# The second pass of a cross attention in units of 4, 4 and 6 key pairs instead of 6 and 8

## The diff under test

The second pass works in units of 4, 4 and 6 pairs, which take banks 0 and 1, 2 and 3, and 4 to 6. There are three exponentials, of 1024, 1024 and 1536 columns, and three score units in a period, where there were two of 1536 and 2048 columns; the areas for the exponentials are six. A period still covers 14 pairs, and the matmuls, their operands and the order of the pairs are the same. In a unit of 4 each half of the rows writes its own bank.

```diff
--- before.py
+++ after.py
@@ -27,12 +27,13 @@
 NG = H // 2
 PIECES = 4
 
-UP = (6, 8)
+UP = (4, 4, 6)
+NU = len(UP)
 ORDER = [(t, a) for m in range(DC) for t in range(T) for a in range(m * PR // DC, (m + 1) * PR // DC)]
-GROUPS = [ORDER[g + w * UP[0]:g + UP[0] + w * UP[1]] for g in range(0, T * PR, sum(UP)) for w in range(2)]
+GROUPS = [ORDER[g + sum(UP[:w]):g + sum(UP[:w + 1])] for g in range(0, T * PR, sum(UP)) for w in range(NU)]
 UNITS = len(GROUPS)
 HU = UNITS // DC
-SLOTS_P = 4
+SLOTS_P = 2 * NU
 WHOLE = 2
 RAW = PR // 2
 
@@ -101,7 +102,7 @@
 
         middle = sb("middle", [P, 4 * 8 * Q])
         mask_all = middle[:, 0:SK // 4].bitcast(i32)
-        probs = [area[:, n * UP[0] * 2 * Q:(UP[0] + n * UP[1]) * 2 * Q] for area in (middle, late) for n in range(2)]
+        probs = [area[:, sum(UP[:n]) * 2 * Q:sum(UP[:n + 1]) * 2 * Q] for area in (middle, late) for n in range(NU)]
         v_in = sb("v_in", [P, 2 * T * H * VW])
         v_ring = v_in[:, :].rearrange("p (b t h w) -> p b t h w", b=2, t=T, h=H)
         w_kv = v_in[:, 2 * PR * Q:2 * PR * Q + 2 * DC * D]
@@ -152,7 +153,7 @@
         ps_a = enter(nc.psum_tensor("ps_a", [P, 7, 512], f32))
         ps_k = enter(nc.psum_tensor("ps_k", [P, 512], f32))
         ps_v = ps_a[:, 6, :]
-        UNIT_BANK = (0, UP[0] // 2)
+        UNIT_BANK = [sum(UP[:n]) // 2 for n in range(NU)]
         attended = ps_k[:, :]
         ps_x = ps_a[:, 4, :]
         flipped_banks = (ps_a[:, 4, :], ps_a[:, 5, :], ps_v, ps_k[:, :])
@@ -247,8 +248,8 @@
             return ps_a[:, bank:bank + 2, 0:HK]
 
         def cell(u, k, ab):
-            if UP[u % 2] == 8:
-                return 2 * ab + k // 4, k % 4
+            if UP[u % NU] == 4:
+                return ab, k
             if ab == 0:
                 return (1, k) if k < 2 else (0, k - 2)
             return (2, k) if k < 4 else (1, k - 2)
@@ -582,7 +583,7 @@
                     act.wait_ge(prob_slots_free, n + 1)
                     width = len(GROUPS[u % UNITS]) * 2 * Q
                     nc.scalar.activation(probs[u % SLOTS_P][:, 0:width],
-                                         ps_a[:, UNIT_BANK[u % 2]:UNIT_BANK[u % 2] + UP[u % 2] // 2, :].rearrange("p a n -> p (a n)"),
+                                         ps_a[:, UNIT_BANK[u % NU]:UNIT_BANK[u % NU] + UP[u % NU] // 2, :].rearrange("p a n -> p (a n)"),
                                          ACT.Exp).then_inc(exp_done, 1)
 
 
@@ -1096,7 +1097,7 @@
 
                 def score(b_par, u, shared):
 
-                    base = UNIT_BANK[u % 2]
+                    base = UNIT_BANK[u % NU]
                     if masked:
                         places = [(cell(u, k, ab), t) for k, (t, _) in enumerate(GROUPS[u]) for ab in range(2)]
                         for (bank, at), t in places:
@@ -1106,13 +1107,13 @@
                     for k, (t, a) in enumerate(GROUPS[u]):
                         for ab in range(2):
                             bank, at = cell(u, k, ab)
-                            if UP[u % 2] == 6 and (k, ab) == (4, 1):
+                            if UP[u % NU] == 6 and (k, ab) == (4, 1):
                                 pe.wait_ge(shared_scored, shared)
                             half = slice(ab * PAIR_ROWS, (ab + 1) * PAIR_ROWS)
                             last = nc.tensor.matmul(ps_a[:, base + bank, at * Q:(at + 1) * Q],
                                                     k_stack[half, b_par, a, t * P:(t + 1) * P], q_stack[half, a, ab, :],
                                                     start=not masked, stop=True, skip_group_check=True)
-                            if UP[u % 2] == 6 and (k, ab) == (1, 0):
+                            if UP[u % NU] == 6 and (k, ab) == (1, 0):
                                 last.then_inc(shared_scored, 1)
                     last.then_inc(scored, 1)
 
@@ -1139,12 +1140,12 @@
                 def two_blocks(i, final):
 
 
-                    for u in range(0, 2 * UNITS, 2):
-                        ending = final and u == 2 * UNITS - 2
-                        for w in (u, u + 1):
+                    for u in range(0, 2 * UNITS, NU):
+                        ending = final and u == 2 * UNITS - NU
+                        for w in range(u, u + NU):
                             if not ending:
                                 pe.wait_ge(exp_done, i * (2 * UNITS) + w + 1)
-                                nxt = (w + 2) % (2 * UNITS)
+                                nxt = (w + NU) % (2 * UNITS)
                                 if nxt == 0:
                                     arrive(i * 2 + 2, 0, 0)
                                 if nxt == HU:
@@ -1154,18 +1155,19 @@
                                     arrive(i * 2 + 1, 1, 0)
                                 if nxt == UNITS + HU:
                                     arrive(i * 2 + 1, 1, 1)
-                                score(nxt // UNITS, nxt % UNITS, i * UNITS + w // 2 + 2)
+                                score(nxt // UNITS, nxt % UNITS, i * (2 * UNITS // NU) + w // NU + 2)
                         if u % UNITS == 0:
                             pe.wait_ge(v_back[u // UNITS], i * 16 + 16)
-                        for w in (u, u + 1):
+                        for w in range(u, u + NU):
                             if ending:
                                 pe.wait_ge(exp_done, i * (2 * UNITS) + w + 1)
                             add_up(w // UNITS, w % UNITS, w % SLOTS_P)
 
                 arrive(0, 0, 0)
-                for u in range(2):
-                    pe.wait_ge(first_rows_set, u + 1)
-                    pe.wait_ge(second_rows_set, u + 1)
+                for u in range(NU):
+                    if u != 1:
+                        pe.wait_ge(first_rows_set, u // 2 + 1)
+                        pe.wait_ge(second_rows_set, u // 2 + 1)
                     score(0, u, 1)
                 for _ in range(WARM_PASS):
                     nc.tensor.matmul(attended, zeros_b[:, 0:P], zeros_b[:], start=False, stop=False, skip_group_check=True)
```

## The computation

```python
def _L0_xattn_ref(q, k, v, attention_mask, Wq, bq, Wk, bk, Wv, bv):
    ...
    qh = (q @ Wq.T + bq).reshape(B, Sq, N_HEAD, D_HEAD)
    kh = (k @ Wk.T + bk).reshape(B, Sk, N_HEAD, D_HEAD)
    vh = (v @ Wv.T + bv).reshape(B, Sk, N_HEAD, D_HEAD)
    scores = jnp.einsum('bqhd,bkhd->bhqk', qh, kh) / np.sqrt(D_HEAD)
    scores = jnp.where(attention_mask[:, None, :, :], NEG_FILL, scores)
    probs = jax.nn.softmax(scores, axis=-1)
    out = jnp.einsum('bhqk,bkhd->bqhd', probs, vh)
    return out.reshape(B, Sq, N_HEAD * D_HEAD)

x = x + _L0_xattn_ref(_layernorm(x, axis=-1), ctx_1024, ctx_1024, ...)
x = x + _L0_attn_ref(_layernorm(x, axis=-1), L0_attn_Wqvk, L0_attn_Wo)
x = x + _L0_ffn_ref(_layernorm(x, axis=-1), L0_ffn_w_gate, L0_ffn_w_up, L0_ffn_w_down)
```

## Where the time went without the edit

| | |
|---|---|
| median of 3 runs | 474.45 us (473.86 to 479.38) |
| the profiled execution | 475.08 us, span 473.4 us |
| busy over the span | PE 448.7 us, DVE 347.9 us, ACT 384.1 us, POOL 100.2 us |
| busy from 240 to 420 us, in the second pass | PE 179.41 us, ACT 166.35 us, DVE 109.89 us |
| granted clock of TensorE from 240 to 420 us | 1.00 |
| score matmuls (L1112) and add-up matmuls (L1126) in the chain that ended last | 21% and 20% of the span |

### Profiler output for the unedited kernel

How to read it: one execution, slowest core, us unless ns; L and a number is a source line. 1 busy time by engine, 2 the same in 40 slices (tenths; PEclk the granted TensorE clock), 3 DMA queues, 4 the chain that set the end, 5 groups by cost and what they waited for, 6 DMA issues and landing times.

```text
span 473.4 us, 16042 instructions
## 1 busy us (share of the span) xinstructions
PE 448.7 (95%) x6464; PEld 353.3 (75%) x6464; DVE 347.9 (73%) x483; ACT 384.1 (81%) x436; POOL 100.2 (21%) x101
## 2 busy tenths in 40 slices
PE   7899999999999999996999999999999999999896
PEld 4776667766677676772698999999999999985463
DVE  5779999999999999999479988445555434605566
ACT  6688888888888888875698999999999999992433
POOL 1599533333333334306000000000000000000000
PEclk9999999999999999997999999999999999999999
DMA  7997656765557755948988698778789878100000
GB/s 252 345 384 264 223 207 246 296 247 214 213 212 295 285 216 209 363 188 287 422 316 289 242 329 295 272 264 297 259 287 331 279 276 268 70 3 1 1 2 15
DMA packets 33259, 112.01 MB, mean 237 GB/s; under 512 B 4048, under 2 KB 10576, under 8 KB 33232
## 3 DMA queue, kind: packets, MB, share of 16 engines
q1 hardware_dynamic: 29056, 105.07, 60.0%
q0 software_dynamic: 4032, 6.42, 4.7%
q10 hardware_dynamic: 144, 0.13, 0.1%
HBM read 74.44 MB, written 33.96 MB: 229 GB/s over the span
## 4 chain that ended last, share of the span: by engine, by line
PE 69%; DVE 11%; ACT 8%; issue 7%; SPq 2%; DMA 1%; POOL 0%; ACTq 0%; DVEq 0%; POOLq 0%
PE ps_a L1112 21%; PE ps_k L1126 20%; PE ps_a L967 10%; PE ps_k L958 10%; PE ps_a L1001 4%; ACT early L513 3%; DVE block_max L716 3%; DVE early L721 3%; ACT k_stack L466 1%; DMA ctx_b<-in_ctx 1%; DVE early L752 1%; ACT k_hi L497 1%; PE ps_a L1292 1%; PE ps_k L1309 1%; PE ps_a L1012 1%
## 5 line engine op out<-in xcount | busy, mean ns | idle before, releaser
L716 DVE TENSOR_REDUCE block_max<-ps_a 128x2 f32<-128x896 f32 x112 | 120.9, 1083 | 0.0
L1112 PEld LDWEIGHTS ps_a<-q_stack,k_stack 64*128 64x128 f32 x1568 | 96.3, 187 | 14.2 <-issue 12.5
L1112 PE MATMUL ps_a<-q_stack,k_stack 64*128 64x128 f32 x1568 | 105.5, 279 | 0.8 <-DVE q_stack L762 0.4
L513 ACT CAST early<-ps_a 128x896 bf16<-128x896 f32 x104 | 94.7, 910 | 6.1 <-PE ps_a L1001 6.1
L584 ACT ACTIVATE middle<-ps_a 128x1536 f32<-128x1536 f32 (+1 forms) x56 | 90.2, 1663 | 10.1 <-PE ps_a L1112 10.1
L584 ACT ACTIVATE early<-ps_a 128x1536 f32<-128x1536 f32 (+1 forms) x56 | 90.2, 1663 | 5.0 <-PE ps_a L1112 5.0
L967 PE MATMUL ps_a<-w_hi,k_stack 128*128 128x256 f32 x392 | 68.5, 297 | 0.0
L721 DVE TENSOR_TENSOR early<-early 128x896 bf16<-128x896 bf16 x104 | 65.6, 631 | 0.6
L958 PE MATMUL ps_k<-k_stack,w_hi 128*128 128x448 f32 x224 | 60.7, 391 | 2.7 <-issue 1.3
L967 PEld LDWEIGHTS ps_a<-w_hi,k_stack 128*128 128x128 f32 x392 | 53.0, 188 | 11.3 <-issue 11.2
L1001 PE MATMUL ps_a<-k_hi,q_pair 32*128 32x448 bf16 x448 | 42.7, 370 | 10.9 <-ACT early L513 8.7
(11 more groups left out here) (198 smaller groups left out, 495.9 us busy)
## 6 DMA issues: line engine op xcount, KB each, us to landing
k_stack<-k_hi_scratch SPq DMA_DIRECT2D x68, 448.0 KB, 5.2
v_scratch<-early SPq DMA_DIRECT2D x14, 952.0 KB, 5.2
v_in<-v_scratch SPq DMA_DIRECT2D x14, 952.0 KB, 5.3
k_hi_scratch<-k_hi SPq DMA_DIRECT2D x28, 448.0 KB, 2.5
k_lo_scratch<-k_lo SPq DMA_DIRECT2D x16, 448.0 KB, 3.2
k_stack<-k_lo_scratch SPq DMA_DIRECT2D x16, 448.0 KB, 5.2
ctx_b<-in_ctx SPq DMA_DIRECT2D x7, 896.0 KB, 6.8
early<-in_ctx SPq DMA_DIRECT2D x6, 896.0 KB, 7.0
```

The lines of the kernel that those rows point to most:

```text
L513: nc.scalar.copy(staged[:, u % 2], pair_scores(u, 0)).then_inc(max_copied, 1)
L716: nc.vector.tensor_reduce(block_max[:, 2 * u:2 * u + 2, par], pair_scores(u, 1), AX.X, ALU.max).then_inc(max_taken, 1)
L1112: last = nc.tensor.matmul(ps_a[:, base + bank, at * Q:(at + 1) * Q], k_stack[half, b_par, a, t * P:(t + 1) * P], q_stack[half, a, ab, :], ...
```

## Timing with the edit

New time over old: 0.9928, so faster.

The changed kernel took 471.52 us as a median (469.95 to 475.37), the kernel before, run beside it, 475.06 us. The ratio is 0.9928, with a 95% interval of 0.9907 to 0.9949: some 3.4 us are saved, where 6.4 us were forecast. The profiled execution took 471.32 us, its span is 469.6 us, 3.8 us less than before.

The account below looks back on a forecast made before the run. TensorE, hiddenly waiting for ScalarE in the second pass, was taken to bound it and afterwards to run unhindered; 474.45 us less 6.4 us (about 6.2 plus perhaps 0.2) gave 468 us. Predicted 468.2 us, 8 in 10 between 465.0 and 473.0.

Parts of the forecast that it names:

- a wait was hidden in records that show TensorE busy: Second pass, score phases: the second unit's scores wait for the exponentials to end, 0.78 or 0.67 us into the next phase.
- the 0.115 us a period that the forecast had: Second pass: the loop through TensorE and ScalarE costs 0.115 us in each period.
- The step that failed: Second pass: TensorE no longer waits, which saves 54 times 0.115 us, about 6.2 us.
- TensorE's undisturbed period: Second pass: without the wait a period takes about 3.35 us, against starts 3.465 us apart on average.
- The exponentials: ScalarE, second pass: 1.035 us for 1024 columns, about 3.31 us for three, with 0.107 us overlap back to back.
- the way to a slower kernel: Without overlap of three exponentials, ScalarE needs 3.52 us a period, becomes the limit, and the kernel ends at about 477.5 us.
- Start and end of the pass: Start and end of the second pass give perhaps 0.2 us more saving.
- the main one: Second pass, its periods: 54 times 0.115 us, about 6.2 us saved, all on the path that sets the end.
- a saving of 3 us: Second pass: if less of the wait is hidden than read, the saving shrinks to 3 us.

## Review

### Why the forecast had the cause right and the size wrong

**The main cause.** A period of the second pass is a phase of scores and then the products with the values. Before, TensorE waited for ScalarE in the score phases: the scores of the unit of 8 key pairs could not start until the exponential of the scores in its four PSUM banks had ended, and that made every second period about 0.115 us longer. Periods of 3.41 and 3.52 us took turns. With units of 4, 4 and 6 the exponentials start sooner, 0.71 us into a phase instead of 0.97 us, and the last banks are wanted later, at 0.89 us instead of 0.66 us. Every steady period takes 3.40 to 3.41 us; 26 long periods of 53 gave 26 x 0.115 = 3.0 us of the 3.8 us by which the span fell. The proof that it was this wait and not TensorE's order: with the old units kept and the second exponential cut from 2048 to 1536 columns, which leaves out the scores of its last bank, all steady periods took 3.40 to 3.41 us and the kernel 0.9918 of its time (0.9886 to 0.9951), against 0.9928 (0.9907 to 0.9949) for the change.

**That a wait was hidden in records that show TensorE busy** was forecast, and it held: 0.80 us into a long phase no weight load was in flight. In every steady phase the first weight load of the unit of 8 came 0.05 us after the exponential had ended, on average 0.717 us into the short phases and 0.830 us into the long ones. With the second exponential cut short it came at 0.664 us, where the forecast had read about 0.66 us. The scores were thus held up by 0.05 and 0.17 us in turn, 0.11 us on average, close to the 0.115 us a period that the forecast had.

**The step that failed** is that the period would give all of this wait back. The forecast put TensorE's undisturbed period at 3.35 us, as 0.66 us to the first load of the unit of 8 and 2.69 us from there to the next phase. The first term held. The 2.69 us had been read right behind a wait; with no wait this stretch takes 2.74 us, and the period is 3.405 us. So the wait in a short phase cost nothing, the one in a long phase 0.115 us, and a period lost 0.06 us on average, half of what was forecast. That TensorE needs 3.405 us in the changed kernel too was seen with the third of the new exponentials cut from 1536 to 1024 columns, which leaves out one bank of its scores: the three took 2.86 us in place of 3.29 us, ScalarE idled 0.55 us a period, and the period did not move.

**Why the stretch is longer without a wait.** The weights of the two halves of the rows are loaded in pairs. In a unit of 6 both halves write the middle bank, and a semaphore holds the second half back; there its loads fall 0.05 us behind, and they stay about 0.046 us behind through the unit of 8. Behind a wait both halves start together again, so the wait hid this delay. With the units of 4, 4 and 6, the two scores that share the bank put elsewhere, over two others, and the semaphore gone, the loads stayed in pairs and the period fell from 3.405 to 3.36 us: 0.045 us of the missing 0.055 us. The old units were not run this way, so for them the cause rests on the starts of the loads. The Trainium skill, TensorEngine Tiling (Array Packing), section Gotcha 1: PSUM Pressure, says that different row tiles cannot access the same PSUM bank at once and that the software has to keep them apart. The row tiles here are the two halves of the rows; no run lets both into one bank unguarded, and what keeping them apart costs, together with the sharing, is this 0.045 us a period. The remaining 0.01 us was not traced further.

**The exponentials were sized well.** 1.035 us was estimated for 1024 columns and 1.022 us measured; 3.31 us for three in a row, and 3.29 us measured. The Trainium skill, ScalarE: Activation LUTs, section What ACT_TABLE_LOAD costs, gives 186 ns plus 0.833 ns a column for an activation with immediate scale and bias, by which 1024 columns are estimated at 1.04 us, and about 93 ns of overlap between two back to back. The trace is close to both: 1.022 us, and 2 x 1.022 + 1.461 - 3.29 = 0.215 us for two overlaps, 0.11 us each. ScalarE did not become the limit, which the forecast had named as the way to a slower kernel. That three exponentials cost something by themselves was seen with the old units: with the one of 2048 columns issued as two and announced together, the long period grew to 3.58 or 3.59 us and the kernel took 1.0058 of its time (1.0024 to 1.0092).

**Start and end of the pass** were put at 0.2 us. In the two traces they gave 0.36 us ahead of the third score phase and 0.29 us behind the last, 0.65 us in all. That this term came out larger is luck: it hides in part how far the main one missed, 3.17 us measured where about 6.2 us were forecast for the periods. The forecast had also named a saving of 3 us, for the case that less of the wait was hidden. The saving came near it, but for another reason, since the scores were held up for as long as it had read.

### What to carry to other kernels

When the starts of a loop's phases alternate between two distances, look for two engines that wait for each other across two passes of the loop. Here the sum of the two distances, 6.93 us, was the chain through both engines: 0.97 us from a phase to its exponentials, 3.22 us for these, 0.05 us to the scores that they release, and 2.69 us to the phase after next. The shorter distance, 3.41 us, was already the free one.

A piece that is timed right behind a wait can be shorter than the same piece in free flow, as the wait lets what had fallen behind catch up: here 2.69 us against 2.74 us. Before a lower bound is built from such pieces, compare it with the shortest period of the trace: here 3.41 us, where the pieces gave 3.35 us and the free period was 3.405 us.

Smaller units helped this loop because each was released on its own; the same extra exponential without the finer release only made the chain longer.

### What the runs showed of the hardware that was not expected

A page that shows TensorE busy for 179.41 of 180 us held waits of about 0.05 and 0.17 us in turn ahead of the unit of 8; only the weight loads showed them. The score loads of the two halves of the rows run two at a time, 0.003 to 0.004 us apart. A bank that both halves write, with its semaphore, puts the second half 0.05 us behind, which costs the changed kernel 0.045 us in every period; in the kernel before, the wait that followed in each period made up for it.
